# Graph layers with the node factors moved behind the relu, plain one-hot picks, a bias row and a three-pass projection

### Which function is being tuned?

```python
val = dinv[row] * cinv[col]                 # per edge, from the degrees
for W, b in ((W0, b0), (W1, b1), (W2, b2)):
    h = x @ W
    msg = val[:, None] * h[col]
    x = relu(segment_sum(msg, row, n) + b)
x = x_in + x                                # residual
...                                         # layernorm, logits, softmax, slices, attention
```

### Which lines change?

The factors of a node are positive, so they pass through the relu. In the middle layers `pick` becomes a plain one-hot (127 slots), and the 128th slot holds the bias: its row of `others` is the bias, loaded once for each buffer, and its row of `pick` is loaded for each tile from a new table `root_dram` (the root of the degree) as 512 bytes. ScalarE makes the relu and rounds it to fp32r (`high_part`), VectorE makes the remainder (`low_part`), and the projection is a product of three fp32r passes. The scaling of the output goes from VectorE to ScalarE. In the last layer the separate bias matmul goes, and the `near` load comes there from layer 0. The general path's sums are read as own rows. The set-up splits the weights of the layers and turns a second table of factors.

```diff
@@ graph_layer, SyncE
+                for i in range(G):
+                    sp.dma_start(others[i][P - 1:P, :], k["b"].rearrange("(a n) -> a n", a=1)).then_inc(bias_in, 16)
-                def load_near(t): ...
+                def load_root(t):
                     b = t.slot(B)
                     if t.reused(B):
+                        wait_apart(sp, sums, t.plus(1 - B).n, c.passed)
+                    sp.dma_start(pick[P - 1:P, b, :], roots[:, bass.ds(t.n * P, P)]).then_inc(root_in[b], 16)
...
-                for t in steps(sp, -8, NT, 2 * NEAR, end=NT, ahead=8, buffers=2 * NEAR):
-                    at(t, 6, load_own)
-                    at(t, 0, store_y)
-                    if find:
-                        at(t, 8, load_near)
+                    for t in steps(sp, -7, NT, B, end=NT, ahead=7):
+                        at(t, 7, load_own)
+                        at(t, 5, load_root)
+                        at(t, 0, store_y)
@@ TensorE
                     pe.wait_ge(own_scaled, t.n + 1)
                     pe.wait_ge(picks, t.n + 1)
+                    pe.wait_ge(root_in[q], t.uses(B) * 16 + 16)
                     if t.reused(B):
-                        pe.wait_ge(relu_done, t.plus(1 - B).n)
+                        pe.wait_ge(low_done, t.plus(1 - B).n)
...
                     for f in range(FC):
-                        last = nc.tensor.matmul(ps_out[b], hT[:, q, f * P:(f + 1) * P], k["w"][:, f, :],
-                                                start=(f == 0), stop=(f == FC - 1))
+                        last = split_product(nc, ps_out[b], [part[:, q, f * P:(f + 1) * P] for part in hT],
+                                             [part[:, f, :] for part in k["w_parts"]], f == 0, f == FC - 1)
@@ VectorE
-                        V.scalar_tensor_tensor(pick[:, b, :], iota[:, :P], k["slot_node"][:, bass.ds(t.n, 1)],
-                                               near[:, q, j * P:(j + 1) * P], ALU.is_equal, ALU.mult,
-                                               accum_out=k["slot_dinv"][:, bass.ds(t.n, 1)]).then_inc(picks, 1)
...
+                    V.tensor_scalar(pick[0:P - 1, b, :], iota[0:P - 1, :P], k["slot_node"][0:P - 1, bass.ds(t.n, 1)],
+                                    None, ALU.is_equal).then_inc(picks, 1)
...
-                    V.tensor_scalar(y[:, q, :], ps_out[b], k["cinv"][:, bass.ds(t.n, 1)], None,
-                                    ALU.mult).then_inc(y_done, 1)
-                for t in steps(dve, -3, NT, 2 * NEAR, end=NT, ahead=3, buffers=2 * NEAR):
-                    at(t, 3, pick_others)
-                    at(t, 3, scale_own)
-                    at(t, 0, scale_out)
+                def low_part(t):
+                    q = t.slot(B)
+                    dve.wait_ge(high_done, t.n + 1)
+                    if t.reused(B):
+                        dve.wait_ge(outs_done, t.plus(1 - B).n)
+                    V.scalar_tensor_tensor(hT[1][:, q, :], ps_sum[q], 0.0, hT[0][:, q, :], ALU.max,
+                                           ALU.subtract).then_inc(low_done, 1)
+                for t in steps(dve, -4, NT, B, end=NT, ahead=4):
+                    at(t, 4, pick_others)
+                    at(t, 4, scale_own)
+                    at(t, 2, low_part)
@@ ScalarE
-                    for f in range(FC):
-                        part = slice(f * P, (f + 1) * P)
-                        last = nc.scalar.activation(hT[:, q, part], ps_sum[q][:, part], ACT.Relu,
-                                                    bias=k["bT"][:, f:f + 1])
+                    nc.scalar.activation(hT[0][:, q, :], ps_sum[q], ACT.Relu).then_inc(high_done, 1)
+
+                def scale_out(t):
...
+                    nc.scalar.activation(y[:, q, :], ps_out[b], ACT.Copy,
+                                         scale=k["out_scale"][:, bass.ds(t.n, 1)]).then_inc(y_done, 1)
+                for t in steps(act, -2, NT, B, end=NT, ahead=2):
+                    at(t, 2, high_part)
+                    at(t, 0, scale_out)
@@ last_layer
-                    nc.tensor.matmul(ps_sum[b], k["bias_pick"][:], k["gb_parts"][:], start=True, stop=False)
                     pe.wait_ge(picks, t.n + 1)
                     pe.wait_ge(others_in[o], t.uses(G) * 16 + 16)
-                    nc.tensor.matmul(ps_sum[b], pick[:, q, :], others[o][:], start=False, stop=True).then_inc(sums, 1)
+                    nc.tensor.matmul(ps_sum[b], pick[:, q, :], others[o][:], start=True, stop=True).then_inc(sums, 1)
...
+                    dve.wait_ge(near_in[n], t.uses(2 * NEAR) * 16 + 16)
+                    V.scalar_tensor_tensor(pick[0:P - 1, b, :], iota[0:P - 1, :P],
+                                           k["slot_node"][0:P - 1, bass.ds(t.n, 1)],
+                                           near[0:P - 1, n, j * P:(j + 1) * P], ALU.is_equal, ALU.mult).then_inc(picks, 1)
```

More of the change, by code:

```diff
@@ L227, in gnn_ffn @@
         gw_sb = sb("gw_sb", [P, LAYERS, FC, D])
-        gb_sb = sb("gb_sb", [P, D])
-        gbT = sb("gbT", [P, LAYERS, FC])
+        gw_parts = [sb(f"gw_{part}", [P, LAYERS - 1, FC, D], FP32R) for part in ("high", "low")]
         bias_pick = sb("bias_pick", [P, P], FP32R)
-        gb_parts = sb("gb_parts", [P, D], FP32R)
         blog_parts = sb("blog_parts", [P, INNER], FP32R)
@@ L302, in gnn_ffn @@
                 ]
[L303 removed]
+                LOADS = 16 * (len(pairs) + 1)
                 @block.sync
@@ L309, in _ @@
                     with nc.allow_non_contiguous_dma("small vectors, once"):
-                        for l in range(LAYERS):
-                            sp.dma_start(gbT[:, l, :], gb[l].rearrange("(f p) -> p f", p=P)).then_inc(loaded, 16)
                         sp.dma_start(bx_sb[:], b_x.rearrange("(h c) -> c h", c=C)).then_inc(loaded, 16)
@@ L393, in _ @@
                                                     ident[:, P // 2:P // 2 + 1].to_broadcast([P, P]), ALU.add))
-                    for parts, whole, n in ((gb_parts, gb_sb, D), (blog_parts, blog, INNER)):
+                    for parts, whole, n in ((blog_parts, blog, INNER),):
                         ch.link(nc.vector.tensor_copy(high_part[:, 0:n], whole[:]))
@@ L398, in _ @@
                                                         ALU.subtract))
+                    later = gw_sb[:, 1:LAYERS, :, :]
+                    ch.link(nc.vector.tensor_copy(gw_parts[0][:], later))
+                    ch.link(nc.vector.tensor_tensor(gw_parts[1][:], later, gw_parts[0][:], ALU.subtract))
                     ch.link(nc.vector.tensor_copy(wlog[0][:], product[:]))
@@ L678, in _ @@
                     ch.link(V.tensor_reduce(most[:], counts[:], AX.X, ALU.max))
-                    ch.link(V.tensor_scalar(over[:], most[:], float(P), None, ALU.is_gt))
+                    ch.link(V.tensor_scalar(over[:], most[:], float(P - 1), None, ALU.is_gt))
                     ch.link(V.tensor_tensor(over[:], over[:], bad[:, 0:1], ALU.max))
@@ L716, in _ @@
                     ch.link(V.tensor_tensor(deg[:], deg[:], selfs[:], ALU.add))
+                    ch.link(V.tensor_scalar(selfs[:], selfs[:], over[:], None, ALU.add))
         with Phase(nc) as c:
@@ L735, in gnn_ffn @@
             mask = sb("mask", [P, NT], c=c)
-            by_tile = sb("by_tile", [P, -(-NT // P), P], c=c)
+            by_tile = [sb(f"by_tile{i}", [P, -(-NT // P), P], c=c) for i in range(2)]
+            root_of = sb("root_of", [P, NT], c=c)
             ps_sum = ps("ps_sum", [P, NT], c=c)
@@ L752, in gnn_ffn @@
             written = sem("dinv_written", c)
+            roots_written = sem("roots_written", c)
             col_ready = sem("column_copied", c)
@@ L821, in _ @@
                         turn(dinv, 0)
+                        turn(root_of, len(CH))
                         pe.wait_ge(ready, 1)
@@ L856, in root_of_degree @@
                         inverse_root(dinv, chain.link)
[L857 to L860, removed]
+                        chain.link(V.tensor_tensor(root_of[:], dinv[:], raised[:], ALU.mult))
+                        V.tensor_copy(dinv[:], raised[:]).then_inc(masked, 1)
+                        for i in range(2):
+                            for k, (lo, w) in enumerate(CH):
+                                dve.wait_ge(turned, i * len(CH) + k + 1)
+                                V.tensor_copy(by_tile[i][0:w, k, :], ps_t[0:w, :]).then_inc(copied, 1)
                     def ends_of(link, frm, tile, place):
@@ L935, in _ @@
                     ch.link(V.tensor_tensor(own_scale[:], selfs[:], dinv[:], ALU.mult))
+                    ch.link(V.tensor_tensor(out_scale[:], cinv[:], dinv[:], ALU.mult))
                 @block.sync
                 def _(sp):
[L939 to L942, removed]
+                    for i, (dram, done) in enumerate(((dinv_dram, written), (root_dram, roots_written))):
+                        view = dram.rearrange("(t p) a -> t (p a)", p=P)
+                        for k, (lo, w) in enumerate(CH):
```

(154 more changed lines are left out.)

36 lines of the change are left out of this document (11 added, 25 removed).

### Where does the old version spend its time?

How to read it: one execution, slowest core, us unless ns; L and a number is a source line. 1 busy time by engine, 2 the same in 40 slices (tenths; PEclk the granted TensorE clock), 3 DMA queues, 4 the chain that set the end, 5 groups by cost and what they waited for, 6 DMA issues and landing times. The chain is left out here.

```text
span 5016.3 us, 124090 instructions
## 1 busy us (share of the span) xinstructions
PE 4573.2 (91%) x26390; PEld 3762.3 (75%) x26390; DVE 3596.9 (72%) x10958; ACT 2294.3 (46%) x9585; POOL 2139.4 (43%) x3277
## 2 busy tenths in 40 slices
PE   1896665999899998999979999999999998899999
PEld 1332223888778877888868888888888887899999
DVE  5997445777466665666658888888888886677777
ACT  0000001666333333344338888888888885233333
POOL 0564665222466665766654444444444442000000
PEclk9998998999999999999989999999999998899999
DMA  1000002777677776777755555555555553788888
GB/s 27 0 0 2 0 0 64 245 242 234 192 231 233 234 231 196 211 211 209 211 164 174 176 174 177 174 176 174 176 175 175 176 175 109 233 285 283 284 283 267
DMA packets 796090, 875.89 MB, mean 175 GB/s; under 512 B 111128, under 2 KB 663857, under 8 KB 796036
## 3 DMA queue, kind: packets, MB, share of 16 engines
q1 hardware_dynamic: 680436, 746.75, 46.9%
q0 software_dynamic: 63984, 77.31, 6.7%
q10 hardware_dynamic: 51616, 51.26, 3.1%
HBM read 592.72 MB, written 358.90 MB: 190 GB/s over the span
## 5 line engine op out<-in xcount | busy, mean ns | idle before, releaser
L1349 POOL DMA_INDIRECT others<-features,row x782 | 791.1, 1012 | 429.6 <-issue 160.4
L1746 ACT ACTIVATE ex<-ps_log,nmx 128x64 f32<-128x64 f32 x3128 | 931.7, 324 | 49.6 <-DVE nmx L1689 1.3
L1441 ACT ACTIVATE hT<-ps_sum,gbT 128x128 f32<-128x128 f32 x1564 | 488.4, 363 | 815.0 <-PE ps_sum L1373 787.1
L1383 PE MATMUL ps_out<-gw_sb,hT 128*128 128x256 f32 x3128 | 804.8, 380 | 0.0
L1620 PE MATMUL ps_tok<-xn,w 128*128 128x257 f32 x3128 | 741.7, 380 | 0.6 <-DVE w L1702 0.6
L1746 ACT ACTIVATION_READ_ACCUMULATOR ex<-ps_log,nmx 128x1 f32 x3128 | 679.4, 217 | 0.0
L1424 DVE TENSOR_SCALAR y<-ps_out,cinv 128x256 f32<-128x256 f32 x782 | 378.3, 484 | 399.2 <-PE ps_out L1383 398.1
L1620 PEld LDWEIGHTS ps_tok<-xn,w 128*128 128x128 f32 x3128 | 593.9, 190 | 84.1 <-DVE w L1702 1.3
L1373 PE MATMUL ps_sum<-pick,others 128*128 128x128 f32 x3128 | 569.2, 277 | 2.6 <-DMA others<-features,row 2.6
L1383 PEld LDWEIGHTS ps_out<-gw_sb,hT 128*128 128x128 f32 x3128 | 535.4, 191 | 40.7 <-issue 0.4
L1569 POOL DMA_INDIRECT others<-features,row x391 | 431.5, 1104 | 176.5 <-POOL row L145 86.9
(11 more groups left out here) (311 smaller groups left out, 9991.2 us busy)
## 6 DMA issues: line engine op xcount, KB each, us to landing
own<-features SPq DMA_DIRECT2D x1173, 128.0 KB
features<-y SPq DMA_DIRECT2D x782, 128.0 KB
slice_weights<-w SPq DMA_DIRECT2D x391, 256.0 KB
o_w<-slice_weights SPq DMA_DIRECT2D x195, 512.0 KB
x_rows<-y SPq DMA_DIRECT2D x391, 128.0 KB
xres<-in_x SPq DMA_DIRECT2D x390, 128.0 KB
o_x<-x_rows SPq DMA_DIRECT2D x195, 256.0 KB
out<-o_o SPq DMA_DIRECT2D x195, 256.0 KB
```

The source lines that it names most:

```text
L1349: nc.gpsimd.indirect_dma_start(out=others[b][:], out_offset=None, in_=source[0:NT * P, :], in_offset=bass.IndirectOffsetOnAxis(ap=row[:, r ...
L1383: last = nc.tensor.matmul(ps_out[b], hT[:, q, f * P:(f + 1) * P], k["w"][:, f, :], start=(f == 0), stop=(f == FC - 1))
L1441: last = nc.scalar.activation(hT[:, q, part], ps_sum[q][:, part], ACT.Relu, bias=k["bT"][:, f:f + 1])
L1746: nc.scalar.activation(ex[:, b, part], ps_log[b][:, part], ACT.Exp, bias=nmx[:, b, h:h + 1], accum_out=tot[:, b, h:h + 1]).then_inc(exp_do ...
```

### How fast was the old version?

| | |
|---|---|
| median of 3 runs | 5019.1 us (5018.59 to 5022.67) |
| profiled execution, its own time | 5018.08 us |
| its span in the profile | 5016.3 us |
| TensorE matmul / weight load busy | 4573.2 us (91%) / 3762.3 us (75%) |
| VectorE, ScalarE, GpSimd busy | 3596.9, 2294.3, 2139.4 us |
| granted TensorE clock, mean | 0.98 of full speed |
| moved by DMA | 875.89 MB, mean 175 GB/s |

### Did it help?

The kernel now needs 1.2% more time.

The kernel became slower by 1.2%, little but clear of the spread of the runs: 5079.13 us (median of 4 runs, 5076.19 to 5085.44) against 5020.89 us for the kernel before, measured beside it. The ratio is 1.0117, 95% interval 1.0105 to 1.0129.

The account below looks back on a forecast made before the run. It took TensorE, closely followed by GpSimd, to bound the middle layers before, and the small load's path to give 1.46 us a tile after. Sum: 5019 - 37 - 84 - 50 + 5, about 4853 us, range 4785 to 4940.

Parts of the forecast that it names:

- two earlier issues: Middle layers: after a projection's end, ScalarE's scaling and two issues on the queue precede the small load's issue, 1.5 us in all.
- The way to the slower side: Middle layers: small load queued behind 128 KB transfers lands after 3.8 us; period 1.77 us, kernel about 5095 us; slower 0.08.
- GpSimd does not change, 1.40 us: Middle layers: GpSimd's busy time, issue and gaps behind index rows stay 1.35 us a tile, 1.40 with the index copies.
- Six records cost about 0.70 us in place of 0.87, so TensorE needs 1.39: Middle-layer projection: six records at 0.115 us each replace four taking 0.87 us a tile; TensorE would need 1.39 us a tile.
- Both layers become alike: Middle layers: the broadcast of factors leaves layer 0, so both take 1.46 us a tile, 571 us a layer.
- About minus 50 in the last layer: Last layer, bounded by TensorE: the bias matmul goes, worth between 0.115 us and its recorded 0.36; about minus 50 us.
- The set-up gains a few us: Set-up: it grows by a few us, entered in the sum as plus 5 us.

### Why was the prediction wrong?

**The main cause.** In the two middle layers SyncE could not issue three transfers a tile fast enough. The small load of the factors, 512 bytes a tile, was put into the queue that already issued the load of own rows and the store of the result, and with it the queue needs 7.01 us for four tiles, 1.753 us a tile, without a wait in it. The layers ran at 1.752 and 1.747 us a tile, where they had run at 1.695 and 1.561: 22 and 73 us more, where 37 and 84 less were forecast. Issued by ScalarE instead, the load cost so little that the kernel took 4913.20 us; issued by SyncE once for four tiles, with eight tiles a turn of its loop, 4908.61 us; as the change has it, 5079.13 us.

**The step that failed: "two earlier issues" as a delay and not as a rate.** The prediction counted SyncE's issues only in the way of one small load, 1.5 us from the end of a projection to its issue, and took 2.8 us for its landing; a third of both with some jitter made its 1.46 us a tile. It never added up what one tile costs the queue, and so left out the queue's own 1.753 us. The duration of an issue in the timeline, 0.25 to 0.37 us, isn't its price: the next one started 0.44 to 0.68 us later, for there are register instructions between them, and a turn of the loop adds 0.45 to 0.6 us per four tiles. With eight tiles a turn, that alone changed, the kernel took 5038.96 us, 40 us less. The trace of the kernel before had the price: a load of own rows followed a store by 0.55 us (2200.67 to 2201.22) and by 0.62 (2203.92 to 2204.54). Three issues at that distance are 1.65 to 1.86 us a tile, an estimate from these rows, and already above the 1.46.

**The way to the slower side had the right price and the wrong mechanism.** It said that the small load might land after 3.8 us and make the period 1.77 us, about 5095 us; that the time came out near it is chance. The trace after seemed to bear it out, with 80.8 us of TensorE waiting for this load. But the load landed 1.93 us after its issue (the median in layer 1), sooner than even the 2.8 us of the forecast. And with the load kept in SyncE's queue, sent to a buffer that nobody reads, and the wait for it gone, the kernel took 5107.11 us, and the waits stood at the own rows and the stores in its place. A wait for a transfer doesn't say whether it moves slowly or was issued late.

**"GpSimd does not change, 1.40 us": mis-sized.** With the queue relieved, by one load for four tiles, GpSimd needed 1.475 us of a period of 1.517 and was the next limit by its trace, which no run has tested. The sum was taken from a stretch in which GpSimd waited for TensorE 40.2 us of 400; part of its own gaps behind the index rows lay hidden in that wait (30.5 us there, 49.2 us once it was the limit). So the layers, with the queue relieved, came to 1.52 and not to the 1.46 us that the prediction took.

**"Six records cost about 0.70 us in place of 0.87, so TensorE needs 1.39": right in the sum, by luck.** The six take 0.80 us from the start of the first to the next matmul, here with the load issued by ScalarE:

```profile
2200.13 0.37 PE L1170 MATMUL ps_out<-gw_high,hT_high 128*128 128x256 f32 x1
...
2200.93 0.27 PE L1373 MATMUL ps_sum<-ident,scaled_own 128*128 128x128 f32 x1
...
2201.51 0.36 PE L1170 MATMUL ps_out<-gw_high,hT_high 128*128 128x256 f32 x1
```

The tile's other matmuls take 0.58 us (2200.93 to 2201.51), where the prediction left them 0.69; so a tile that waits for nothing takes 1.38. The product was worth little: with one load for four tiles its three passes gained 9.0 us in the whole kernel over one fp32 product (4908.61 against 4917.60), 0.014 us a tile in layer 1 (1.517 against 1.531) of the 0.15 that TensorE alone would allow. In the kernel as changed it did not set the pace: with fp32 put back the time was 5093.37 us.

**"Both layers become alike": right.** With one load for four tiles they took 400 / (3136/12) = 1.531 us (layer 0, 1400 to 1800 us) and 1.517 us. Layer 0's fall from 1.695 to 1.531 us is 64 us, of the 118 us by which that kernel is under the one before (5026.61 us, measured beside it).

**"About minus 50 in the last layer": over-sized.** It gained 4.114 - 4.036 = 0.078 us a tile, 30 us. The starts of TensorE's records show it, before the change:

```profile
3002.54 0.38 PE L1600 MATMUL ps_pair<-ident,xn 128*128 128x128 f32 x2
3002.68 0.36 PE L1588 MATMUL ps_pair<-gb_parts,bias_pick 128*128 128x256 f32 x1
3002.88 0.59 PE L1591 MATMUL ps_pair<-others,pick 128*128 128x256 f32 x2
```

and after it:

```profile
3007.31 0.38 PE L1625 MATMUL ps_pair<-ident,xn 128*128 128x128 f32 x2
3007.57 0.69 PE L1616 MATMUL ps_pair<-others,pick 128*128 128x256 f32 x2
```

From the start of the transposes (ident, xn) to that of the sum (others, pick) it is 0.34 us and 0.26 in these two tiles; over the tiles from 3000 to 4000 us the means are 0.337 and 0.237, and the sum's own matmuls then take 0.02 us longer. So of the 0.20 us that the bias matmul took up, half stayed as a longer distance between its neighbours. The broadcast load of factors came into this layer with the same edit (the transfers are busy 0.63 of the time, 0.56 before), so what the matmul alone is worth isn't shown.

**"The set-up gains a few us", in the sum as 5 us more:** it ended some 3 us earlier.

**What a page says.** The Trainium skill, "DMA: Bandwidth & Descriptors", section "Issuing engines are not separate DMA queues", states that starting transfers from several engines saves only the sequencer's time to initiate them, and that this is usually small beside the transfer. The first half agrees with this case: the bytes of a load stay the same, and to move 782 issues to ScalarE saved 166 us. The second half misleads here: the small load holds the queue some 0.45 us and lands after 1.93, but landings overlap, and issues on one queue follow one another, three a tile.

**Left open.** The kernel whose small load nobody reads is 28 us slower than the kernel as changed, and 20 us of that lie in the two layers, where its SyncE has half a register instruction a tile more; the other 8 us are open. The one with fp32 put back is 14 us slower; 8 us of that lie in the two layers, and why is open too.

### What carries over to other kernels?

Add up the queue that issues transfers like an engine: issues a tile, times the distance of their starts (not their recorded duration), plus the turn of its loop, and set it against the period. A queue that shows no wait over a long stretch is the first suspect for its limit, whatever the compute engines seem to wait for. Small loads that recur every tile go together into one for several tiles, or to an engine with time to spare, and what an engine needs at the least is to be read where it is the limit, since elsewhere its gaps hide in its waits.

### What did the runs show of the hardware that was not expected?

- An issue of 512 bytes held SyncE's queue nearly as long as one of 128 KB: 0.25 us recorded and 0.44 to 0.51 to the next start, against 0.33 to 0.37 recorded and 0.57 to 0.68. For 256 times the bytes that is some 1.3 times the time.
- A turn of a loop on SyncE costs 0.45 us or more: with half of the turns a tile took 0.057 us less, so eight tiles 0.46 us. The gap of the turn itself is 0.92 us in place of 0.57.
- Half a register instruction more a tile in a queue without waits went with 20 us more in 782 tiles.
- A matmul taken out of a full TensorE, in an edit that also brought a load into that layer, gave back 0.078 us a tile, less than the 0.115 us at which such records follow each other in the closing stage.
